# Corner weights read from PSUM, one engine for the squares, and score products on 64 rows in a four-layer image kernel

### What is the reference?

```python
x = x + attention(_gn(x))       # L0: f = l2norm(x); w = clip(f.T f, 0) ** 2; out = values w
x = x + dcn(_gn(x))             # L1: 3x3 deformable convolution, offsets and mask from a convolution
x = x + diag_lstm(_gn(x))       # L2: two LSTMs along the diagonals, left and right
x = x + deform_adaptive(_gn(x)) # L3: deformable convolution with adaptive dilation and mask
```

### What was edited?

- W4 becomes a view of PSUM bank 6, with the 63 x 4 weights of one chunk. `positions` is cut in three: `place` at k = 6, `split` at k = 8, `index_rows` at k = 10, which signals `coords_ready`; the four weight products become `corner_weights` at k = 0 of the chunk that uses them. Three waits of VectorE for itself are gone.
- All squares are ScalarE's; `square` on VectorE is gone, and TensorE waits for one semaphore.
- Scores of image a use KEY[a * 64:(a + 1) * 64, 0], 64 rows on the partitions of the image; half 1 of KEY is no longer written or zeroed for them (two memsets less).
- TensorE's chunks of attention are written out seven times in place of a loop.
- The drain before each tile's gathers is made in L3 too.
- The fifth piece of the samples goes to bank 7, and the value products of the preparation to banks 5 and 4.

```diff
-        W4 = [sb(f"w4_{n}", [P, PREPS * CT, 4]) for n in range(NB)]
+        W4 = PS[:, 6, 0:4 * CT].rearrange("p (r q) -> p r q", q=4)
...
+                        pool.memset(DRAIN[:, :], 0.0).then_inc(pool_drained, 1)
+                        wait_apart(pool, pool_drained, c * TPC + t + 1)
...
-                    mm = pe.matmul(PS[0:keys(k), 2 * (k % S_BUFS) + a, 0:CH], KEY[:, a, k * P:k * P + keys(k)],
-                                   KEY[:, a, bass.ds(j * CH, CH)], start=True, stop=True)
+                    r = slice(a * C, (a + 1) * C)
+                    mm = pe.matmul(PS[0:keys(k), 2 * (k % S_BUFS) + a, 0:CH], KEY[r, 0, k * P:k * P + keys(k)],
+                                   KEY[r, 0, j * CH:(j + 1) * CH], start=True, stop=True)
...
-                if k in ACT_SQ:
-                    wait_apart(pe, weights_act, c * len(ACT_SQ) + ACT_SQ.index(k) + 1)
-                else:
-                    wait_apart(pe, weights_dve, c * len(DVE_SQ) + DVE_SQ.index(k) + 1)
+                wait_apart(pe, squared, c * QT + k + 1)
...
-                    mm = pe.transpose(PS[0:n, 5 + s // 4, (s % 4) * P:(s % 4 + 1) * P],
+                    mm = pe.transpose(PS[0:n, 5 + 2 * (s // 4), (s % 4) * P:(s % 4 + 1) * P],
...
-                with pe.Fori(0, NCH) as j:
-                    if i is None:
+                if i is None:
+                    with pe.Fori(0, NCH) as j:
                         sampling_chunk(m, b, q, None, j, False)
-                    else:
+                else:
+                    for j in range(NCH):
...
+                act.wait_ge(relu_done, c * QT + k + 2)
+                act.activation(AW[0:n, k % A_BUFS], AW[0:n, k % A_BUFS], ACT.Square).then_inc(squared, 1)
...
-                v.memset(KEY[C:P, 0, :], 0.0).then_inc(zeroed, 1)
-                v.memset(KEY[0:C, 1, :], 0.0).then_inc(zeroed, 1)
...
-                        v.tensor_tensor(KEY[r, a, px], G[r, px], RLEN[r, 0, :], ALU.mult)
+                        v.tensor_tensor(KEY[r, 0, px], G[r, px], RLEN[r, 0, :], ALU.mult)
...
+            def index_rows(jj, b, own):
+
+                rows = slice(0, CT) if isinstance(jj, int) else bass.ds(jj * CT, CT)
                 flat = "p t k -> p (t k)"
-                did(v.scalar_tensor_tensor(out=IX[:, :], in0=FF[:, 0].rearrange(flat), scalar=float(PW),
-                                           in1=FF[:, 1].rearrange(flat), op0=ALU.mult, op1=ALU.add))
-                v.tensor_tensor(IU[b][:, rows], IX[:, :], K.image_row[:, :], ALU.add).then_inc(own_dve, 1)
-                own()
-                did(v.tensor_tensor(WL[:, :, :], LO[:, 1], MS[:, :, :], ALU.mult))
-                did(v.tensor_tensor(WH[:, :, :], HI[:, 1], MS[:, :, :], ALU.mult))
-
+                own_step(own, v.scalar_tensor_tensor(out=IX[:, :], in0=FF[:, 0].rearrange(flat), scalar=float(PW),
+                                                     in1=FF[:, 1].rearrange(flat), op0=ALU.mult, op1=ALU.add))
+                v.tensor_tensor(IU[b][:, rows], IX[:, :], K.image_row[:, :], ALU.add)
+                v.tensor_tensor(WL[:, :, :], LO[:, 1], MS[:, :, :], ALU.mult)
+                v.tensor_tensor(WH[:, :, :], HI[:, 1], MS[:, :, :], ALU.mult).then_inc(coords_ready, 1)
+                assert own.n == OWN, (own.n, OWN)
...
+            def corner_weights(c, q):
+
+                v.wait_ge(coords_ready, q + 2)
+                flat = "p t k -> p (t k)"
                 for n, (yw, xw) in enumerate(((LO, WL), (HI, WL), (LO, WH), (HI, WH))):
-                    ins = v.tensor_tensor(W4[b][:, rows, n], yw[:, 0].rearrange(flat), xw[:, :, :].rearrange(flat), ALU.mult)
-                ins.then_inc(coords_ready, 1)
-                assert own.n == OWN, (own.n, OWN)
+                    ins = v.tensor_tensor(W4[:, :, n], yw[:, 0].rearrange(flat), xw[:, :, :].rearrange(flat), ALU.mult)
+                ins.then_inc(corners_ready, 1)
+                v.wait_ge(corners_ready, c + 1)
...
-            def square(c, k):
-                v.wait_ge(relu_done, c * QT + k + 2)
-                w = AW[0:keys(k), k % A_BUFS]
-                v.tensor_tensor(w, w, w, ALU.mult).then_inc(weights_dve, 1)
...
-                w4 = W4[b][:, bass.ds((j * TPC + t) * TAPS, TAPS), :].rearrange("p k q -> p (k q)")\
+                w4 = W4[:, t * TAPS:(t + 1) * TAPS, :].rearrange("p k q -> p (k q)")\
...
-                    for k in range(QT if i is not None else 3 * TPC):
-                        if m is not None and k < 3 * TPC:
+                    for k in range(3 * TPC):
+                        if m is not None:
                             c, t = m * NCH + j, k // 3
                             if k == 3 * (TPC - 1) and att and i is None:
                                 skew_pair(j)
-                            if k == 6 and not last:
-                                positions(q + j, j + 1, b)
-                            elif k == 6 and nxt:
-                                positions(q + j, 0, nxt[1])
+                            if k == 0:
+                                corner_weights(c, q + j - 1)
+                            to = (j + 1, b) if not last else (0, nxt[1]) if nxt else None
+                            if to and k == 6:
+                                own = Count(q + j, OWN)
+                                place(q + j, to[0], own)
+                            if to and k == 8:
+                                split(own)
+                            if to and k == 10:
+                                index_rows(*to, own)
                             if k % 3 == 0:
-                                weigh_corners(c, j, t, b)
+                                weigh_corners(c, t)
                             elif k % 3 == 1:
                                 add_columns(c, t)
                             else:
                                 add_rows(c, t)
-                        if i is not None and k in DVE_SQ:
-                            square(i * NCH + j, k)
                     if i is not None:
                         finish_attention(i * NCH + j, j)
                     if m is not None:
```

More of the change, by code:

```diff
@@ L227, in sampled_layer @@
         RG = TJ // 2
-        OWN = 38 if adaptive else 13
-        ZEROED = 3 + NB + (3 if att else 0)
+        OWN = 35 if adaptive else 10
+        ZEROED = 3 + NB + (1 if att else 0)
         OWN_ATT = Norm.OWN + 2 * NCH
@@ L234, in sampled_layer @@
         USES = [len([t for t in range(TPC) if t % G_BUFS == b]) for b in range(G_BUFS)]
-        ACT_SQ = [k for k in range(QT) if k % 2 == 0]
-        DVE_SQ = [k for k in range(QT) if k % 2]
         assert 3 * TPC + 2 < QT
@@ L668, in prepare_attention @@
                         act.wait_ge(val_mm, i * NCH + j + 1)
-                        o = PS[:, 5 + j % 2, 0:CH]
+                        o = PS[:, 5 - j % 2, 0:CH]
                         act.activation(VAL[:, px], o, ACT.Identity, bias=BV[:, :])
@@ L783, in normalize_for_sampling, with own_step, place @@
                                 ALU.subtract, ALU.mult).then_inc(g_ready, 1)
-            def positions(q, jj, b):
-                own = Count(q, OWN)
-                rows = slice(0, CT) if isinstance(jj, int) else bass.ds(jj * CT, CT)
+            def own_step(own, ins):
+                ins.then_inc(own_dve, 1)
+                v.wait_ge(own_dve, own())
+            def place(q, jj, own):
                 tiles = slice(0, TPC) if isinstance(jj, int) else bass.ds(jj * TPC, TPC)
-                def did(ins):
-                    ins.then_inc(own_dve, 1)
-                    v.wait_ge(own_dve, own())
+                did = lambda ins: own_step(own, ins)
                 v.wait_ge(omT_ready, q + 1)
@@ L826, in positions, with split @@
                 did(v.tensor_scalar(POS[:, :], POS[:, :], 0.0, float(PW - 1), ALU.max, ALU.min))
+            def split(own):
+                did = lambda ins: own_step(own, ins)
                 did(v.tensor_copy(FI[:, :], POS[:, :]))
@@ L834, in positions @@
                 did(v.tensor_scalar(LO[:, :], HI[:, :], -1.0, 1.0, ALU.mult, ALU.add))
+            def index_rows(jj, b, own):
+                rows = slice(0, CT) if isinstance(jj, int) else bass.ds(jj * CT, CT)
                 flat = "p t k -> p (t k)"
-                did(v.scalar_tensor_tensor(out=IX[:, :], in0=FF[:, 0].rearrange(flat), scalar=float(PW),
-                                           in1=FF[:, 1].rearrange(flat), op0=ALU.mult, op1=ALU.add))
-                v.tensor_tensor(IU[b][:, rows], IX[:, :], K.image_row[:, :], ALU.add).then_inc(own_dve, 1)
-                own()
-                did(v.tensor_tensor(WL[:, :, :], LO[:, 1], MS[:, :, :], ALU.mult))
-                did(v.tensor_tensor(WH[:, :, :], HI[:, 1], MS[:, :, :], ALU.mult))
+                own_step(own, v.scalar_tensor_tensor(out=IX[:, :], in0=FF[:, 0].rearrange(flat), scalar=float(PW),
[4 more added lines that the diff above has]
+                assert own.n == OWN, (own.n, OWN)
+            def positions(q, jj, b):
```

(13 more changed lines are left out.)

18 lines of the change are left out of this document (6 added, 12 removed).

### Where does the old version spend its time?

How to read it: one execution, slowest core, us unless ns; L and a number is a source line. 1 busy time by engine, 2 the same in 40 slices (tenths; PEclk the granted TensorE clock), 3 DMA queues, 4 the chain that set the end, 5 groups by cost and what they waited for, 6 DMA issues and landing times. The chain is left out here.

```text
span 14489.8 us, 110898 instructions
## 1 busy us (share of the span) xinstructions
PE 8644.1 (60%) x26294; PEld 3625.3 (25%) x26294; DVE 6885.5 (48%) x8889; ACT 4883.7 (34%) x7671; POOL 8632.6 (60%) x7465
## 2 busy tenths in 40 slices
PE   7888887878788787852188888233332323333322
PEld 2333333323233333321044444111111111111111
DVE  3444545454544545444344444444454454444444
ACT  4444443434344444431178888111111111111100
POOL 0176775757576675767500000477777777777777
PEclk9899898989899898975599999555555555555555
DMA  0122222222222222227522222634343443433332
GB/s 7 37 84 78 87 82 82 82 81 82 81 82 81 83 84 80 85 84 175 139 56 56 58 56 56 127 98 115 97 114 101 114 114 99 115 98 98 97 94 88
DMA packets 1168915, 1277.68 MB, mean 88 GB/s; under 512 B 795967, under 2 KB 924415, under 8 KB 1164671
## 3 DMA queue, kind: packets, MB, share of 16 engines
q0 software_dynamic: 338688, 925.30, 21.6%
q1 hardware_dynamic: 815710, 347.84, 10.5%
q10 hardware_dynamic: 14368, 3.21, 0.1%
HBM read 1080.00 MB, written 195.82 MB: 88 GB/s over the span
## 5 line engine op out<-in xcount | busy, mean ns | idle before, releaser
L423 POOL DMA_INDIRECT b_gathered<-table,b_iu x3528 | 4451.0, 1262 | 1323.9 <-issue 988.5
L423 POOL DMA_INDIRECT d_gathered<-table,d_iu x3528 | 4114.3, 1166 | 1279.1 <-issue 1049.6
L518 PE MATMUL PS<-b_key 128*128 (+1 forms) x5600 | 2557.9, 583 | 18.2 <-ACT b_weights L694 7.3
L543 PE MATMUL PS<-ident,d_sample 128*128 128x128 f32 (+1 forms) x1960 | 504.2, 421 | 3229.5 <-DVE d_sample L893 2996.5
L694 ACT ACTIVATE b_weights<-PS 128x896 f32<-128x896 f32 (+1 forms) x1400 | 1281.8, 916 | 2296.3 <-PE PS L518 1886.3
L531 PE MATMUL PS<-b_weights,b_values 128*64 128x448 f32 (+1 forms) x5600 | 1466.7, 591 | 619.0 <-DVE b_weights L873 585.0
L881 DVE TENSOR_TENSOR d_gathered<-d_gathered,d_w 128x2304 f32<-128x2304 f32 x392 | 1002.6, 2558 | 1494.8 <-DMA d_gathered<-table,d_iu 1451.8
L881 DVE TENSOR_TENSOR b_gathered<-b_gathered,b_w 128x2304 f32<-128x2304 f32 x392 | 1002.2, 2557 | 1395.2 <-DMA b_gathered<-table,b_iu 1391.5
L704 ACT ACTIVATE d_sampleT<-PS 128x512 f32<-128x512 f32 x392 | 233.2, 595 | 3346.0 <-PE PS L543 2676.3
L518 PEld LDWEIGHTS PS<-b_key 128*128 128x128 f32 (+1 forms) x5600 | 994.5, 197 | 1330.5 <-issue 1325.1
L873 DVE TENSOR_TENSOR b_weights<-b_weights 128x896 f32<-128x896 f32 x672 | 731.2, 1088 | 1185.2 <-ACT b_weights L694 943.3
(11 more groups left out here) (224 smaller groups left out, 9533.6 us busy)
## 6 DMA issues: line engine op xcount, KB each, us to landing
b_gathered<-table,b_iu POOLq DMA_INDIRECT x3528
d_gathered<-table,d_iu POOLq DMA_INDIRECT x3528
l_x_and_h<-xs SPq DMA_DIRECT2D x224, 224.0 KB, 3.6
hs<-l_hT SPq DMA_DIRECT2D x224, 224.0 KB, 2.4
d_h<-hs SPq DMA_DIRECT2D x32, 1554.0 KB
table<-b_table_rows SPq DMA_DIRECT2D x208, 128.0 KB, 1.9
table<-d_table_rows SPq DMA_DIRECT2D x208, 128.0 KB
xs<-b_key SPq DMA_DIRECT2D x14, 1568.0 KB
```

Of the source, the lines that this page charges most:

```text
L423: pool.indirect_dma_start(GB[:, g, k, :], None, tables[b], bass.IndirectOffsetOnAxis(ap=ix, axis=0)).then_inc(gathered[g], 16)
L518: mm = pe.matmul(PS[0:keys(k), 2 * (k % S_BUFS) + a, 0:CH], KEY[:, a, k * P:k * P + keys(k)], KEY[:, a, bass.ds(j * CH, CH)], start=True, ...
L543: mm = pe.transpose(PS[0:n, 5 + s // 4, (s % 4) * P:(s % 4 + 1) * P], S[:, t % 2, s * P:s * P + n], K.ident[:, :])
```

### How fast was the old version?

| | us |
|---|---|
| median of 3 runs | 14365.74 (14364.51 to 14372.98) |
| the profiled execution | 14491.91 |
| its span, first to last instruction | 14489.8 |
| busy: PE, DVE, ACT, POOL | 8644.1, 6885.5, 4883.7, 8632.6 |

### Did it help?

The kernel now needs 7.3% less time.

The changed kernel takes **13315.59 us** (median of 3 runs, 13311.14 to 13330.68); beside it the kernel before took 14365.74 us. The ratio is 0.927, 95% interval 0.9249 to 0.9291. The forecast was 13,490 us in a range from 13,230 to 13,830, so the forecast time was 174 us too high.

What follows compares the result with a forecast made beforehand. GpSimd's gathers were taken to bound 105 chunks plus layer 1's last seven, TensorE attention alone. Paired chunks -655, last seven -60, layer 3 -40, attention -105, tails -14, start -7: -881, scaled -873, giving 13,490 us; range 13,230 to 13,830.

Steps and rivals of the forecast that it cites:

- the multiply frees the gathers: Sampling tiles: with its weights in PSUM the multiply stops no gather; the whole stall was taken as freed.
- the 0.95 us that L888 takes a tile: Sampling tiles: the columns' addition after the multiply holds the fourth gather, 0.95 us a tile, ends 0.14 and 1.36.
- The drains: Layer 3: a drain before each tile's gathers costs 0.71 us a tile, 34.8 us a pair, hidden by nothing.
- -13.4 us a chunk in 49 chunks: Pairs with attention and sampling: stalls fall from 20.7 to 7.3 us a chunk, -655 us in all.
- ScalarE as the bound of attention alone: Attention alone: ScalarE needs 1.93 us a step, TensorE 1.80; with handing over 2.0 us was taken.
- The overlap of the scores: Attention: scores on two row halves overlap, 1.70 us becoming 0.90; seven chunks of attention alone gain 105 us.
- The rival without overlap: Attention alone: the scores' overlap fails and only the 105 us gain is lost, 13,600 us; chance 13%.
- the tails: Layer 1: the attention's tail before each next pair gets about 2 us shorter, -14 us in all.
- The scaling: Whole kernel: -881 us of the profiled 14491.9 us was scaled to the median of 14365.7, giving -873 us.
- Attention as the bound in 49 chunks: Pairs with attention and sampling: attention binds at 98 us a chunk, gain there 314 us, 13,825 us; chance 14%.
- the escape of L888: Sampling tiles: the fourth gather goes before the columns' addition, which holds 0.14 us; 12,870 us, half the tiles 13,180; chance 8%.
- the other side: Sampling tiles: the multiply with a PSUM operand still holds gathers, and layer 3 pays drains; 14,525 us; chance 5%.

Runs made afterwards that it cites:

- The first experiment: The changed kernel with only the weights W4 back in SBUF in place of PSUM bank 6: 14426.14 us, 1.0044 times the kernel before.
- before, again: The kernel before, unchanged, profiled a second time in an execution of 14372.91 us; stage comparisons with the changed kernel use this profile.
- the first profile: The kernel before, unchanged, in its first profiled execution, on which the prediction was built: 14491.9 us.
- the second experiment: The changed kernel with only the scores back on 128 rows, with zero halves of KEY: 13451.21 us, 0.9363 of the kernel before.

### Why was the prediction right, and where its sizes were off?

**Right: who binds.** GpSimd sets the pace of 105 chunks, so a change that takes nothing from its instructions is worth its stalls. The after rows fill the pair with the same four terms as the earlier trace rows.

**Right: the multiply frees the gathers, and L888 is next.** The earlier trace rows were the ground for it, 45 gathers beside an addition of 0.62 us; the multiply of 2.55 us with a broadcast behaves alike. The first experiment shows it by the memory alone.

**Mis-sized: the 0.95 us that L888 takes a tile.** It came from a place: L883 0.94 us after the tile's first gather, L888 from 3.53 to 4.89 us. In the kernel after L883 starts some 0.80 to 0.85 us after that gather where it is not late, so L888 has less left to run when the fourth gather has its turn. In the tiles with a start 0.7 to 1.0 us after that gather it holds 0.78 us in layer 1 (210 tiles) and 0.84 us in layer 3 (249 tiles); in the others it holds 0.52 and 0.57 us (taken 0.74). The mean is 0.66 us in layer 1 and 0.74 us in layer 3. In layer 3 the stall of a pair comes out as (3727.1 - 3528 x 0.946) / 8 = 48.7 us where 58.6 stood; the start was right (99.6 us by the second profile, 98 by the prediction). The drains came out at 275 us for 278, and that is luck in part. From before, again to after 46 us of memsets and 1304.4 - (1204.2 - 128.7) = 229 us of idle time are added. But in that the waits for buffers have gone from 25.2 to 3.6 us, which the sum had at 0; without them the drains take 297 us. The forecast took 0.71 us for each tile, while the first tile of a chunk, which follows the wait for coordinates, had no 0.30 us to save and pays its 1.02 us in full. So the gap of 10 us a pair after is 79 of the 95 us by which layer 3 was missed, and the start of 99.6 for 98 another 13. The same term bears on the last seven chunks, where the gain was 84 us and not 60: L888 holds only 0.43 us a tile there, and 1.01 stood in the sum.

Why L883 starts sooner can be seen in part. The landing itself has not moved: where VectorE waits for it, it comes 1.78 to 1.79 us after the ninth gather's end in the kernel after, and 1.79 and 1.80 us in before, again. But the multiply starts 0.024 us behind the landing after, and 0.16 us behind it before (medians). With the weights back in SBUF it is 0.023 us, so the memory is not the reason. The old multiply finds its weights at a place that is computed in the loop (`bass.ds` in the diff), the new one at a fixed place. That fits, but no run separates it from the rest of the change.

**Right by luck, through two errors: -13.4 us a chunk in 49 chunks.** Measured is 13.5 us in six pairs and 14.4 in the first. The stall after is 5.4 us a chunk (37.9 us a pair, from 455.1 - 441 x 0.946), not 7.3, but the start of 20.7 was 1.7 us too high: the same pair has 19.0 us in before, again. A term read from one execution carries that execution's phases.

**Wrong sub-step: ScalarE as the bound of attention alone.** The forecast had a step of 2.0 us, ScalarE at 1.93 before TensorE at 1.80. A step after:

```profile
222.82 1.02 PE L516 MATMUL PS<-b_key 64*128 64x448 f32 x4
223.77 0.97 PE L526 MATMUL PS<-b_weights,b_values 128*64 128x448 f32 x4
...
224.68 1.02 PE L516 MATMUL PS<-b_key 64*128 64x448 f32 x4
```

The scores give way after 0.95 us, the values after 0.91: 1.86 us. ScalarE, at 0.90 + 0.95 us of work and busy 265 of 282 us, follows closely without binding: with 12 of its 25 squares gone the step was the same. The overlap of the scores was right (1.70 us became 0.95, forecast 0.90). Over the stage a step takes 1.88 us (46.9 us for 25), 0.12 us less than forecast, and in 175 steps that is the 20 us by which -105 became -125. The rival without overlap falls with it.

**Mis-sized: the tails.** The attention's tail before each next pair was put at 2 us less, 14 us in all. The gaps between the pairs' gathers fell by 5.3 us on the mean, and the last addition comes 7 us sooner behind the last gather: 39 us in all. These 25 us more, 20 us of attention alone and 13 us of the paired chunks (668 us against 655) are 58 of the 60 us by which the first row of the table was missed.

**The scaling** from 14491.9 to the median took 8 us off the gain. It was of the right kind and the wrong place: the longer time of the first profile lay in the phases and in late buffers, not in a share of every stage.

**The rivals.** Attention as the bound in 49 chunks fell by the second experiment, the escape of L888 by the holds that are left (beside L888 in 364 of 392 tiles of layer 1 and 369 of layer 3), the other side by the first.

### What carries over to other kernels?

Where GpSimd issues indirect gathers and is the bound, count VectorE's long instructions that take two operands from SBUF: here those of 448 elements and more could hold a gather to their own end, while none of 71 gathers was longer beside an addition of 7 elements (L801). To move one operand to PSUM freed the gather and did not lengthen the instruction; what it needs is a free bank. Two operands are not the only case: L774, in the last point below, held gathers with one. When the stall is left to a shorter instruction, its price is set by its place against the gathers, and an estimate from the places of another kernel is good for the sign of a large term and hardly for tenths of a microsecond. A gain on an engine that has slack (here scores on 64 rows in 49 chunks) shows only in the stage where that engine binds.

### What did the runs show of the hardware that was not expected?

- More work made the program faster: a copy of 0.61 us in each of 784 tiles, 478 us of VectorE, gained 243 us.
- The drains of layer 3 cost more than their time: 269 us of their own (less the buffer waits that they cover) and 73 us by the phase in which they leave the gathers.
- Two executions of one program differ in phase: the mean gather of layer 1 was 1.262 us in one and 1.249 in the other, and with the late buffers that is 0.8% of the whole time (14489.8 against 14371.1 us).
- An addition of 1152 elements whose PSUM operand spans three banks takes 1.35 us, as from SBUF, and the multiply of 2304 takes 2.55 us with either memory.
- An instruction with a single tensor operand can hold a gather too. L774 normalises 3136 elements a partition from SBUF to SBUF by two values a partition (1.91 us). In layer 3 of the kernel after, seven gathers had their turn beside it, and all seven were held to its end; so were five of five beside L868, a tensor_scalar of 896 elements (0.63 us). Others with one tensor operand did not do so: 100 of the 101 gathers beside the reciprocal L870 were undisturbed, and none of 547 was held to the end of the pause's copy from PSUM. What separates the two kinds no run here shows. Two rows of after:

```profile
8896.92 1.91 DVE L774 TENSOR_SCALAR d_gp<-d_x,d_gn_group,d_gn_rstd 128x3136 f32<-128x3136 f32 x1
8897.42 2.23 POOL L420 DMA_INDIRECT d_gathered<-table,d_iu  x1 [0.30 <-issue]
```

The gather ends at 8899.65, 0.82 us after L774's end.
